# Decoder layer on one core: batches turned at the ends of steps, key norms ahead of batch norms, earlier up-weight splits, two heads by chunks

## The chip, the core and the metric

One core of a Trainium2 chip runs the whole layer in one launch. The metric is the device time of one execution in microseconds (us), as the median of several runs. Of the core's engines, PE multiplies matrices and transposes through an identity, DVE and ACT are the vector and the scalar engine, POOL is GpSimd, and SP issues nearly all transfers. Each engine works through its own list in order, and the lists meet in semaphores.

## The reference

```
x = layernorm(x + attention(x))            # 8 x 128 x 512; 32 heads, 8 key/value heads of 128, causal, distance bias
x = layernorm(x + cross_attention(x, ctx)) # 32 heads, keys and values from [ctx, x]; rms_norm on q and k
x = layernorm(x + ffn(x))                  # silu gate, hidden size 1376, tiled weights with low-rank additions
```

All numbers are float32.

## The kernel before

Each attention runs 64 steps: step `s` is key/value head `g = s // 8` and batch `b = s % 8`. The first attention is `first(g, b)` in every engine's code, the second `second(g, b)`; the last five steps of the second, with the start of the feed-forward in them, are `tail`. Every engine has its own `first`, `second` and `tail`, and the order of the calls in them is the order of that engine's instructions.

To keep float32 accuracy, every operand of a product is split in a high part (`..H`, made by ACT, `high`) and a low part (`..L`, made by DVE or POOL with a subtraction, `low`), and each product is three matmuls, as in `parts`.

A step is a pipeline over three steps. On PE in `second`: `scores(1, s)`; `weigh_values(1, s-2)`, which needs the split probabilities PH/PL; `project_kv(1, s+3)`, first half from the context, second half from x; `project_q_heads` of step s+3; `project_out(1, s)`, which needs the split outputs OH/OL of step s-2. Around it DVE takes the row maximum (`maximum`), ACT the exponentials (`exps`), POOL divides by the sums (`normalise`), DVE turns 32 x 32 blocks (pT), four transfers to DRAM and one back turn the rest (PT), ACT and DVE split it (`high_probs`, `low_probs`). Queries and keys go the same way (qkT, QKt); the keys are normed on POOL (kms, krs, kn) before DVE turns them in `turn_blocks_k`.

**The join.** Steps 61 to 63 of the first attention and the first steps of the second overlap: `crossing` calls `second` of step s-64 inside `first` of steps 61 to 65 (`JOIN = TAIL = 61`). A batch c of the first attention's result is there normalised (`norm_stats` on DVE, `norm_apply` on POOL: rstd by a power, then one pass over acc), turned by PE (`turn_norm`, four transposes) and split (`take_norm` on ACT and DVE), and the second attention's `project_kv` and `project_q_heads` of batch c wait for it (`dve_lnt`). NORM_TURN says at which step which batch is turned.

**The start.** SP loads the first query weights, four chunks of x, further weights, then four more chunks. ACT and DVE split each as it lands, and PE projects head 0 chunk by chunk, then head 1, then keys and values, then heads 2 and 3.

**The tail.** `split_wg(0)` and `(1)` split the up and gate weights (ACT wgH, DVE wgL, 1376 columns each), `split_b13` the low-rank factors (bb), `split_w2` the down weights. PE turns batches for the feed-forward (`turn_x2`) and goes on with `project_out` and `lora_in`.

Of the kernel before, what the change touches and what calls it, by code (L numbers as in the profile page):

```python
# [30 lines left out]
B = 8  # L31
# [23 lines left out]
NORM_TURN = ({STEPS - 4: 0, STEPS - 2: 2, STEPS - 1: 3}, {i: i + 4 for i in range(2)}, {i: i + 4 for i in (2, 3)})  # L55
# [47 lines left out]
def build(nc, t):  # L103
    with ExitStack() as top:
# [228 lines left out]
        def kv_one(g, b):  # L333

            return live(g, b, 3) and not (peeled(g) and B * g + b < -1)

        def kv_early(g, b):

            return peeled(g) and B * g + b in (-2, 0)
# [29 lines left out]
        def _(sp):  # L369
# [119 lines left out]
            for i in range(2 * NC):  # L489
                n, c = i // NC, i % NC  # L490
                cols = slice(n * HALF, (n + 1) * HALF)
                sp.dma_start(xraw[:, c, cols], t["xT"][c][:, cols]).then_inc(in_x[i], 16)
                if i == NC - 1:
                    load_q(0, 1)
                    load_kv(0)
                    load_q(0, 2)
                    load_q(0, 3)
# [30 lines left out]
        def _(pe):  # L528
# [21 lines left out]

            def project_q(g, b):
                gq, half, m = q_block(g, b)
                n = B * g + b + 4
                if half == 0:
                    pe.wait_ge(dve_wq if m < 2 else pool_wq, 2 * gq + m % 2 + 1)
                if peeled(g) and n in (4, 5, 6):
                    pe.wait_ge(dve_q[0], {4: 3, 5: 2, 6: 1}[n])
                elif not peeled(g) or n > 6:
                    pe.wait_ge(dve_q[0], n)
                for c in range(NC):  # L560
                    if peeled(g) and n in (0, 4):
# [190 lines left out]
            def first(g, b):  # L752
                s = B * g + b
                if live(g, b, 0):
                    scores(0, g, b)
                if first_turn(g, b):
                    turn_keys(g, b)
                if kv_early(g, b):
                    project_kv(0, g, b, 2)
                if live(g, b, -2) and not late_pv(g, b):  # L760
                    weigh_values(0, s - 2, b - 2)
                if q_live(0, g, b):
# [12 lines left out]

            def second(g, b):
                s = B * g + b
                if peeled(g) and s in NORM_TURN[1]:
                    turn_norm(NORM_TURN[1][s])
# [12 lines left out]
                if peeled(g) and s in NORM_TURN[2]:  # L792
                    turn_norm(NORM_TURN[2][s])
                if live(g, b, -2):
                    project_out(1, g, b)
# [48 lines left out]
        def _(act):  # L844
# [157 lines left out]
            def first(g, b):  # L1002
# [6 lines left out]
                if peeled(g) and s in NORM_TURN[0] and s > JOIN:  # L1009
                    take_norm(NORM_TURN[0][s])  # L1010
# [39 lines left out]
            def second(g, b):  # L1050
# [11 lines left out]
                if peeled(g) and s in NORM_TURN[1]:  # L1062
                    take_norm(NORM_TURN[1][s])
# [12 lines left out]
                if peeled(g) and s in NORM_TURN[2]:  # L1076
                    take_norm(NORM_TURN[2][s])
# [11 lines left out]
                if peeled(g) and s == TAIL - 2:  # L1089
# [3 lines left out]
                    split_wg(0)  # L1093

            def tail(g, b):
# [17 lines left out]
                if s == TAIL:  # L1113
                    split_wg(1)
                if s < TAIL + 2:
                    split_b13(s - TAIL)
# [11 lines left out]
            split_wq(0, 0)  # L1128
            def split_x(n):
                for c in range(NC):  # L1130
# [4 lines left out]
            split_x(0)  # L1135
            split_wq(0, 1)
            split_wkv(0)
            split_wq(0, 2)
            split_wq(0, 3)
            split_x(1)  # L1140
# [23 lines left out]
        def _(dve):  # L1164
# [188 lines left out]
            def first(g, b):  # L1353
# [24 lines left out]
                if peeled(g) and s in NORM_TURN[0] and s > JOIN:  # L1378
                    take_norm(NORM_TURN[0][s])
# [53 lines left out]
            def second(g, b):  # L1433
# [26 lines left out]
                if peeled(g) and s in NORM_TURN[1]:  # L1460
                    take_norm(NORM_TURN[1][s])
# [18 lines left out]
                if peeled(g) and s in NORM_TURN[2]:  # L1480
                    take_norm(NORM_TURN[2][s])
                if live(g, b, -2):
                    residual(1, g, b)
                if peeled(g) and STEPS - B <= s - 2 < TAIL - 3 and live(g, b, -2):
                    norm_stats(1, s - 2 - (STEPS - B))

            def tail(g, b):
# [3 lines left out]
                if s == STEPS - 1:  # L1491
                    lora_low(s - TAIL - 1)
                if s < STEPS:
                    maximum(g, b)
                if s > TAIL:
                    if s != STEPS - 1:
                        lora_low(s - TAIL - 1)
# [5 lines left out]
                if s == TAIL:  # L1503
                    norm_stats(1, 2)
                    split_wg(0)
# [4 lines left out]
                if s == TAIL + 1:  # L1510
                    split_wg(1)
# [4 lines left out]
                if s <= STEPS:  # L1516
                    take_xs(s - TAIL)
                    residual(1, g, b)
                else:
# [11 lines left out]
            def split_x(n):  # L1531
                for c in range(NC):
# [7 lines left out]
            split_x(0)  # L1540
            split_wq(0, 1)
            split_wkv(0)
            split_x(1)
# [27 lines left out]
        def _(pool):  # L1571
# [68 lines left out]
            def first(g, b):  # L1640
# [3 lines left out]
                if peeled(g) and LATE_SUM.start <= s < STEPS:  # L1644
# [11 lines left out]
                crossing(second, g, b)  # L1656

# [6 lines left out]
            def second(g, b):  # L1664
# [6 lines left out]
                if peeled(g) and 0 <= s < 3:  # L1671
                    norm_apply(0, s + 5)
# [130 lines left out]
```

## Time and profile before

| | us |
|---|---|
| runs shown: median (lowest to highest of 3) | 1380.79 (1380.02 to 1381.05) |
| profiled execution: time | 1381.78 |
| its span, first to last instruction | 1380.0 |
| PE busy in it | 1358.9 (98%) |
| DVE, ACT, POOL busy | 1061.0, 848.5, 594.6 |
| mean granted clock of PE, share of full | 0.998 |

Times inside the execution are counted from the span's first instruction; 1.8 us of the profiled time lie around the span. The profiled execution is 1.0 us over the median. The start of the program is at 0 to 25 us, the join at 530 to 625, the tail at 1250 to 1300, and the feed-forward follows to the end.

### The profile page before, as it was taken

The page shows a single profiled execution, that of the slowest core. Times are in us where ns is not written, and L with a number is a line of the kernel's source. Part 1 is how long each engine was busy: PE and PEld are TensorE (multiplying, and loading weights), DVE is VectorE, ACT ScalarE, POOL GpSimd, SP SyncE. Part 2 cuts the span into 40 slices and gives each one's busy share as a digit, 9 for nine tenths or more (in the row PEclk, how much of TensorE's full clock was granted, in tenths as well). Part 3 has the DMA queues.
Part 4 walks back from the last instruction along what each step waited for, and adds up shares of the span by engine and source line. Part 5 has one row for each costly group of instructions (what it writes and reads, how often), then busy time and mean ns, then how long its engine had stood idle before and what let it go on. Part 6 is the DMA issues. An engine that isn't in the chain of part 4 may idle for free.

```text
span 1380.0 us, 25912 instructions
## 1 busy us (share of the span) xinstructions
PE 1358.9 (98%) x7804; PEld 1193.4 (86%) x7804; DVE 1061.0 (77%) x1954; ACT 848.5 (61%) x2886; POOL 594.6 (43%) x945
## 2 busy tenths in 40 slices
PE   9999999999999999999999999999999999999998
PEld 7888888888888888888888888888888888888887
DVE  6777787878787878778777787776877877778888
ACT  6555564645455555567676676776766767666543
POOL 2232222313132235665454543544545545456865
PEclk9999999999999999999999999999999999999999
DMA  7353434344444453576677667666776667667101
GB/s 254 104 166 101 137 106 129 106 129 108 130 108 130 108 159 95 146 207 174 196 204 189 185 196 200 199 196 184 198 202 187 194 187 205 189 195 213 52 16 46
DMA packets 162952, 214.94 MB, mean 156 GB/s; under 512 B 18353, under 2 KB 115377, under 8 KB 162481
## 3 DMA queue, kind: packets, MB, share of 16 engines
q1 hardware_dynamic: 162864, 214.02, 54.7%
q8 instruction: 26, 0.43, 0.1%
q14 instruction: 62, 0.50, 0.1%
HBM read 133.73 MB, written 80.22 MB: 155 GB/s over the span
## 4 chain that ended last, share of the span: by engine, by line
PE 80%; DVE 6%; issue 4%; POOL 4%; DMA 3%; ACT 2%; SPq 1%; POOLq 0%; DVEq 0%; ACTq 0%
PE ps L662 21%; PE ps L587 17%; PE ps L548 12%; PE ps L565 10%; PE ps L647 9%; PE ps L621 6%; PE ps L614 2%; POOL pr L1592 1%; PE ps L714 1%; DMA turned_p<-pT 1%; PE ps L616 1%; ACT pr L928 1%; DVE junk L1230 1%; POOL acc L1599 1%; DVE PL L1166 1%
## 5 line engine op out<-in xcount | busy, mean ns | idle before, releaser
L1590 POOL TENSOR_TENSOR pr<-pr,rsum 128x128 f32<-128x128 f32 (+1 forms) x128 | 65.2, 510 | 669.8 <-DVE rsum L1275 669.8
L928 ACT ACTIVATE pr<-ps,nbias,qsc 128x256 f32<-128x256 f32 x256 | 141.1, 562 | 112.4 <-DVE nbias L1425 112.4
L662 PE MATMUL ps<-woH,OH 128*128 128x512 f32 x512 | 200.9, 392 | 2.0 <-DVE OL L1166 1.9
L662 PE MATMUL ps<-woL,OH 128*128 128x512 f32 x512 | 200.0, 391 | 0.0
L662 PE MATMUL ps<-woH,OL 128*128 128x512 f32 x512 | 199.3, 389 | 0.0
L1592 POOL TENSOR_SCALAR pr<-pr,rsum 128x128 f32<-128x128 f32 (+1 forms) x384 | 171.9, 464 | 0.0
L846 ACT ACTIVATE OH<-ps 128x512 fp32r<-128x512 f32 x128 | 76.8, 600 | 148.3 <-PE ps L647 148.3
L587 PE MATMUL ps<-wkH,xH 128*128 128x256 f32 x512 | 145.6, 284 | 0.0
L587 PE MATMUL ps<-wkH,xL 128*128 128x256 f32 x512 | 144.9, 283 | 0.0
L587 PE MATMUL ps<-wkL,xH 128*128 128x256 f32 x512 | 144.8, 283 | 0.0
L1017 ACT ACTIVATE pr<-sc_b,nmax 128x128 f32<-128x128 f32 x256 | 99.8, 391 | 61.5 <-DVE nmax L1366 61.4
L1166 DVE TENSOR_TENSOR PL<-PT,PH 128x512 fp32r<-128x512 f32 x186 | 136.7, 761 | 0.3 <-ACT PH L846 0.3
L1083 ACT ACTIVATE ps<-ps 128x128 f32<-128x128 f32 x256 | 67.8, 265 | 91.8 <-DVE qkT L1318 91.8
L1275 DVE RECIPROCAL rsum<-sums 128x4 f32<-128x4 f32 x128 | 22.8, 178 | 131.7 <-ACT pr L928 81.4
L846 ACT ACTIVATE PH<-PT 128x512 fp32r<-128x512 f32 x186 | 112.2, 646 | 9.8 <-DMA PT<-turned_p 9.6
L662 PEld LDWEIGHTS ps<-woH,OH 128*128 128x128 f32 x512 | 96.3, 188 | 21.8 <-DVE OL L1166 3.4
L662 PEld LDWEIGHTS ps<-woH,OL 128*128 128x128 f32 x512 | 96.2, 188 | 20.6
L662 PEld LDWEIGHTS ps<-woL,OH 128*128 128x128 f32 x512 | 96.4, 188 | 17.5
L1166 DVE TENSOR_TENSOR OL<-ps,OH 128x512 fp32r<-128x512 f32 x128 | 87.9, 687 | 21.2 <-ACT OH L846 21.2
L587 PEld LDWEIGHTS ps<-wkH,xH 128*128 128x128 f32 x512 | 98.0, 191 | 4.5 <-DVE wkL L1166 2.2
L565 PE MATMUL ps<-xH,wqH 128*128 128x512 f32 x256 | 100.3, 392 | 1.2 <-DVE xL L1166 0.9
L548 PE MATMUL ps<-wqH,xH 128*128 128x512 f32 x256 | 100.5, 393 | 0.0
(173 smaller groups left out, 4193.9 us busy)
## 6 DMA issues: line engine op xcount, KB each, us to landing
turned_p<-pT SPq DMA_DIRECT2D x244, 128.0 KB, 2.4
PT<-turned_p SPq DMA_DIRECT2D x61, 512.0 KB, 3.7
turned_qk<-qkT SPq DMA_DIRECT2D x256, 96.0 KB, 2.1
QKt<-turned_qk SPq DMA_DIRECT2D x64, 384.0 KB, 3.6
turned_p<-pT SPq DMA_DIRECT2D x256, 80.0 KB, 1.9
PT<-turned_p SPq DMA_DIRECT2D x64, 320.0 KB, 2.9
rawq<-in_wq SPq DMA_DIRECT2D x64, 256.0 KB, 3.4
rawko<-in_wo SPq DMA_DIRECT2D x64, 256.0 KB, 4.1
```

The costliest lines, as they stand in the source:

```text
L548: mm = pe.matmul(ps[:, B_P0, :], l, r, start=c == 0 and i == 0, stop=c == NC - 1 and i == 2)
L565: mm = pe.matmul(ps[:, q_bank(g, b), :], l, r, start=c == 0 and i == 0, stop=c == NC - 1 and i == 2)
L587: mm = pe.matmul(ps[:, B_P1, j * 2 * HD:(j + 1) * 2 * HD], l, r, start=c == 0 and i == 0, stop=c == NC - 1 and i == 2)
L621: mm = pe.matmul(out, l, r, start=i == 0, stop=i == 2)
L647: mm = pe.matmul(ps[:, B_O, :], l, r, start=j == 0 and i == 0, stop=j == a and i == 2)
L662: mm = pe.matmul(ps[:, B_Y, :], l, r, start=n == 0 and i == 0, stop=n == HPG - 1 and i == 2)
L846: return act.activation(out, src, ACT.Copy, scale=scale)
L928: x = act.activation(pr[:, h, :].rearrange("p (j k r) -> p k j r", j=2, k=4), keys, ACT.Exp, bias=nbias[:, h:h + 1], scale=qsc[:, b % 2, h ...
L1017: x = act.activation(pr[:, h, 0:S], sc_b[:, h * S:(h + 1) * S], ACT.Exp, bias=nmax[:, h:h + 1], accum_out=sums[:, h:h + 1])
L1083: x = act.activation(head, head, ACT.Square, accum_out=qss[:, h:h + 1])
L1166: return dve.tensor_tensor(out, src, f32(hi), ALU.subtract)
L1592: x = pool.tensor_scalar(pr[:, h, 0:n], pr[:, h, 0:n], rsum[:, h:h + 1], 1.0, ALU.mult, ALU.mult)
```

## The change

At the join, batches 2 to 7 are turned at the end of a `second` (steps -2 to 3), behind the projections and ahead of `project_out`, where before batches 2 and 3 were turned in `first` ahead of the crossing, 4 and 5 at the start of `second`, and 6 and 7 already there. `take_norm` follows on ACT and DVE. On POOL the pass of a batch's norm goes behind the key norm and the query scale of the step. In steps 1 and 2 of the second attention DVE splits the probabilities ahead of the turning of the keys. At the tail both up-weight splits stand earlier (on ACT both after step 59, on DVE at the ends of steps 59 and 60), the splits of bb one step later on ACT, and a step's `take_xs` and `residual` go to the next step, behind its maximum. At the start heads 0 and 1 are projected together, chunk by chunk, with the loads and splits in that order; the first keys and values follow head 2.

```diff
-NORM_TURN = ({STEPS - 4: 0, STEPS - 2: 2, STEPS - 1: 3}, {i: i + 4 for i in range(2)}, {i: i + 4 for i in (2, 3)})
+NORM_TURN = ({STEPS - 4: 0}, {i: i + 4 for i in range(-2, 4)})
...
-            return live(g, b, 3) and not (peeled(g) and B * g + b < -1)
+            return live(g, b, 3) and not (peeled(g) and B * g + b < -2)
...
-            return peeled(g) and B * g + b in (-2, 0)
+            return peeled(g) and B * g + b == 0
...
+                if i == 0:
+                    load_q(0, 1)
                 if i == NC - 1:
-                    load_q(0, 1)
+                    load_q(0, 2)
                     load_kv(0)
-                    load_q(0, 2)
                     load_q(0, 3)
...
+            def project_two_heads():
+                for c in range(NC):
+                    pe.wait_ge(dve_x, c + 1)
+                    for m in range(2):
+                        if c == 0:
+                            pe.wait_ge(dve_wq, m + 1)
+                        for i, (l, r) in enumerate(parts(wqH[:, m, c], wqL[:, m, c], xH[:, c, 0:HALF], xL[:, c, 0:HALF])):
+                            mm = pe.matmul(ps[:, q_bank(-1, m + NC), :], l, r, start=c == 0 and i == 0, stop=c == NC - 1 and i == 2)
+                        if c == NC - 1:
+                            mm.then_inc(q_done[0], 1)
@@ PE, second @@
-                if peeled(g) and s in NORM_TURN[2]:
-                    turn_norm(NORM_TURN[2][s])
+                if peeled(g) and s in NORM_TURN[1]:
+                    turn_norm(NORM_TURN[1][s])
                 if live(g, b, -2):
                     project_out(1, g, b)
@@ ACT, second, s == TAIL - 2 @@
                     split_wg(0)
+                    split_wg(1)
@@ ACT, tail @@
-                if s == TAIL:
-                    split_wg(1)
-                if s < TAIL + 2:
-                    split_b13(s - TAIL)
+                if TAIL < s < STEPS:
+                    split_b13(s - TAIL - 1)
@@ DVE, second @@
+                if peeled(g) and s in (1, 2):
+                    low_probs(1, s - 1)
                 if live(g, b, 3):
                     turn_blocks_k(g, b)
-                if live(g, b, -1):
+                if live(g, b, -1) and not (peeled(g) and s in (1, 2)):
                     low_probs(1, s - 1)
-                if peeled(g) and s in NORM_TURN[2]:
-                    take_norm(NORM_TURN[2][s])
+                if peeled(g) and s in NORM_TURN[1]:
+                    take_norm(NORM_TURN[1][s])
...
+                if peeled(g) and TAIL - 2 <= s < TAIL:
+                    split_wg(s - TAIL + 2)
@@ DVE, tail @@
+                if TAIL < s <= STEPS:
+                    take_xs(s - TAIL - 1)
                 if s > TAIL:
-                    if s != STEPS - 1:
-                        lora_low(s - TAIL - 1)
+                    lora_low(s - TAIL - 1)
+                if TAIL < s <= STEPS:
+                    residual(1, (s - 1) // B, (s - 1) % B)
+                if s > TAIL:
                     low_outputs(1, s - 2, b - 2)
@@ POOL, first @@
-                if peeled(g) and LATE_SUM.start <= s < STEPS:
+                if peeled(g) and LATE_SUM.start <= s < JOIN:
                     norm_apply(0, s - 3 - (STEPS - B))
...
                 crossing(second, g, b)
+                if peeled(g) and JOIN <= s < STEPS:
+                    norm_apply(0, s - 3 - (STEPS - B))
@@ POOL, second @@
-                if peeled(g) and 0 <= s < 3:
-                    norm_apply(0, s + 5)
...
                 if live(g, b, 2):
                     query_scale(g, b)
+                if peeled(g) and 0 <= s < 3:
+                    norm_apply(0, s + 5)
```

DVE at the join, step 1 of the second attention, before (ve ends the batch's statistics, xL is `take_norm`, QL the new values' low part, pT and qkT block turnings, kn the normed keys, PL0 and PL1 the low probabilities of step 0, nmax the next step's maximum):

```order
L1179 TENSOR_SCALAR ve<-mv 128x1
L1166 TENSOR_TENSOR xL<-ps,xH 128x4x128
L1166 TENSOR_TENSOR QL<-ps,QH 128x256
L1305 STREAM_TRANSPOSE pT<-pr 128x1024
L1318 STREAM_TRANSPOSE qkT<-ps 128x4x128
L1322 STREAM_TRANSPOSE qkT<-kn 128x4x64
L1166 TENSOR_TENSOR PL0<-PT,PH0 128x512
L1166 TENSOR_TENSOR PL1<-PT,PH1 128x512
L1420 TENSOR_REDUCE nmax<-ps 128x4
```

The same place now:

```order
L1188 TENSOR_SCALAR ve<-mv 128x1
L1175 TENSOR_TENSOR QL<-ps,QH 128x256
L1314 STREAM_TRANSPOSE pT<-pr 128x1024
L1327 STREAM_TRANSPOSE qkT<-ps 128x4x128
L1175 TENSOR_TENSOR PL0<-PT,PH0 128x512
L1175 TENSOR_TENSOR PL1<-PT,PH1 128x512
L1331 STREAM_TRANSPOSE qkT<-kn 128x4x64
L1175 TENSOR_TENSOR xL<-ps,xH 128x4x128
L1427 TENSOR_REDUCE nmax<-ps 128x4
```

PL0 and PL1 have passed the turning of kn, and xL has gone from ahead of pT to behind it.

POOL in the same step, before (pr is `normalise`, rstd and acc the batch norm, kms, krs and kn the key norm, qsc the query scale):

```order
L1590 TENSOR_TENSOR pr<-pr,rsum 128x256
L1592 TENSOR_SCALAR pr<-pr,rsum 128x256 x3
L1597 TENSOR_TENSOR rstd<-ve,mhalf 128x1
L1599 TENSOR_SCALAR acc<-acc,mv,rstd 128x512
L1676 TENSOR_TENSOR kms<-kss,eps 128x2
L1678 TENSOR_TENSOR krs<-kms,mhalf 128x2
L1681 TENSOR_TENSOR kn<-kraw,krs 128x256
L1662 TENSOR_TENSOR qsc<-qms,mhalf 128x4
```

and now:

```order
L1599 TENSOR_TENSOR pr<-pr,rsum 128x256
L1601 TENSOR_SCALAR pr<-pr,rsum 128x256 x3
L1685 TENSOR_TENSOR kms<-kss,eps 128x2
L1687 TENSOR_TENSOR krs<-kms,mhalf 128x2
L1690 TENSOR_TENSOR kn<-kraw,krs 128x256
L1673 TENSOR_TENSOR qsc<-qms,mhalf 128x4
L1606 TENSOR_TENSOR rstd<-ve,mhalf 128x1
L1608 TENSOR_SCALAR acc<-acc,mv,rstd 128x512
```

The key norm and the query scale have passed the batch norm.

DVE at the end of step 59 and in step 60, before (nmax and nbias are `maximum` of step 60, OL the low outputs of step 58):

```order
L1179 TENSOR_SCALAR ve<-mv 128x1
L1420 TENSOR_REDUCE nmax<-ps 128x4
L1425 TENSOR_TENSOR nbias<-nmax,qsc 128x4
L1166 TENSOR_TENSOR QL<-QKt,QH 128x4x128
L1338 SCALAR_TENSOR_TENSOR KHL<-QKt,qkw,KHL 128x256
L1431 TENSOR_SCALAR qms<-qss 128x4
L1275 RECIPROCAL rsum<-sums 128x4
L1166 TENSOR_TENSOR OL<-ps,OH 128x512
```

and now:

```order
L1188 TENSOR_SCALAR ve<-mv 128x1
L1175 TENSOR_TENSOR wgL<-wraw,wgH 128x1376
L1427 TENSOR_REDUCE nmax<-ps 128x4
L1432 TENSOR_TENSOR nbias<-nmax,qsc 128x4
L1175 TENSOR_TENSOR QL<-QKt,QH 128x4x128
L1347 SCALAR_TENSOR_TENSOR KHL<-QKt,qkw,KHL 128x256
L1438 TENSOR_SCALAR qms<-qss 128x4
L1284 RECIPROCAL rsum<-sums 128x4
L1175 TENSOR_TENSOR OL<-ps,OH 128x512
```

The first wgL has come in ahead of the maximum of step 60; the second stands likewise at the end of step 60, ahead of the low outputs of step 59.

## Rows read from the trace of the kernel before

**Rows 1.** The page, part 1: busy time of each engine, share, instructions.

```profile
PE 1358.9 (98%) x7804; PEld 1193.4 (86%) x7804; DVE 1061.0 (77%) x1954; ACT 848.5 (61%) x2886; POOL 594.6 (43%) x945
```

**Rows 2.** Waits of PE, whole span: line waited for, total us, times, longest.

```profile
PE ps L647 <- DVE PL L1166: 6.3, 9, 1.9
```

**Rows 3.** Timeline of PE at the join: start, us, instruction [idle before <-releaser].

```profile
586.18 0.66 PE L672 MATMUL ps<-ident,acc 128*128 128x128 f32 x4 [0.67 <-POOL acc L1599]
...
597.77 0.28 PE L621 MATMUL ps<-KHL,QL 128*128 128x256 f32 x1
599.90 0.47 PE L647 MATMUL ps<-PH,QH 128*128 128x512 f32 x1 [1.86 <-DVE PL L1166]
...
601.52 0.52 PE L647 MATMUL ps<-PH,QH 128*128 128x512 f32 x1 [0.68 <-DVE PL L1166]
...
602.70 0.41 PE L587 MATMUL ps<-wkH,cH 128*128 128x256 f32 x1
...
605.04 0.39 PE L587 MATMUL ps<-wkH,cL 128*128 128x256 f32 x1
...
605.39 0.28 PE L587 MATMUL ps<-wkL,xH 128*128 128x256 f32 x1
...
606.47 0.28 PE L587 MATMUL ps<-wkL,xH 128*128 128x256 f32 x1
```

**Rows 4.** Windows: length, busy (count) of PE, PEld, DVE, ACT, POOL, PEclk, DMA, GB/s.

```profile
602.00:605.00 3.00, 3.00 (x14) 2.81 (x13) 2.64 (x6) 2.17 (x8) 0.60 (x1) 0.50 0.55 180
```

**Rows 5.** Timeline of DVE at the join.

```profile
595.54 0.67 DVE L1318 STREAM_TRANSPOSE qkT<-ps 128x512 f32<-128x512 f32 x1
598.74 0.45 DVE L1322 STREAM_TRANSPOSE qkT<-kn 128x256 f32<-128x256 f32 x1 [2.52 <-POOL kn L1681]
599.11 2.36 DVE L1166 TENSOR_TENSOR PL<-PT,PH 128x512 fp32r<-128x512 f32 x2
```

**Rows 6.** Timeline of POOL at the join.

```profile
592.95 1.39 POOL L1592 TENSOR_SCALAR pr<-pr,rsum 128x256 f32<-128x256 f32 x3
...
594.98 2.07 POOL L1599 TENSOR_SCALAR acc<-acc,mv,rstd 128x512 f32<-128x512 f32 x1
...
598.09 0.61 POOL L1681 TENSOR_TENSOR kn<-kraw,krs 128x256 f32<-128x256 f32 x1
```

**Rows 7.** Timeline of ACT at the join.

```profile
594.78 1.15 ACT L846 ACTIVATE PH<-PT 128x512 fp32r<-128x512 f32 x2 [1.17 <-DMA PT<-turned_p]
```

**Rows 8.** DVE's line L1166, 598 to 604 us: count, min/median/max ns.

```profile
L1166 DVE TENSOR_TENSOR PL<-PT,PH x2: 649/1218/1786, 599.1 to 599.7; 128x512 fp32r<-128x512 f32 x2
```

**Rows 9.** Timeline of DVE at the tail.

```profile
1254.47 1.22 DVE L1420 TENSOR_REDUCE nmax<-ps 128x4 f32<-128x1024 f32 x1
...
1258.73 0.69 DVE L1166 TENSOR_TENSOR OL<-ps,OH 128x512 fp32r<-128x512 f32 x1 [0.31 <-ACT OH L846]
...
1266.12 0.69 DVE L1166 TENSOR_TENSOR OL<-ps,OH 128x512 fp32r<-128x512 f32 x1 [1.10 <-ACT OH L846]
...
1270.49 1.58 DVE L1166 TENSOR_TENSOR wgL<-wraw,wgH 128x1376 fp32r<-128x1376 f32 x1
```

**Rows 10.** Timeline of PE at the tail: project_out (L662), weigh_values (L647).

```profile
1259.74 0.39 PE L662 MATMUL ps<-woH,OH 128*128 128x512 f32 x1
...
1272.89 0.47 PE L647 MATMUL ps<-PH,QH 128*128 128x512 f32 x1 [0.46 <-DVE PL L1166]
...
1277.88 0.50 PE L662 MATMUL ps<-woH,OH 128*128 128x512 f32 x1 [0.83 <-DVE OL L1166]
...
1286.43 0.50 PE L662 MATMUL ps<-woH,OH 128*128 128x512 f32 x1 [0.40 <-DVE OL L1166]
```

**Rows 11.** Timelines of DVE (first row) and PE at the start.

```profile
7.35 0.69 DVE L1166 TENSOR_TENSOR xL<-acc,xH 128x512 fp32r<-128x512 f32 x1 [0.38 <-ACT xH L846]
...
12.50 0.39 PE L565 MATMUL ps<-xH,wqL 128*128 128x512 f32 x1
12.73 0.28 PE L587 MATMUL ps<-wkH,xH 128*128 128x256 f32 x1
```

More of the change, by code:

```diff
@@ L560, in project_q @@
                 for c in range(NC):
-                    if peeled(g) and n in (0, 4):
+                    if peeled(g) and n == 4:
                         pe.wait_ge(dve_x, NC * half + c + 1)
@@ L761, in first @@
                     weigh_values(0, s - 2, b - 2)
-                if q_live(0, g, b):
+                if peeled(g) and s == -NC:
+                    project_two_heads()
+                elif q_live(0, g, b) and not (peeled(g) and s == 1 - NC):
                     project_q(g, b)
@@ L777, in second @@
                 s = B * g + b
-                if peeled(g) and s in NORM_TURN[1]:
-                    turn_norm(NORM_TURN[1][s])
                 if live(g, b, 0):
@@ L1008, in first @@
                     high_outputs(0, s - 2, b - 2)
-                if peeled(g) and s in NORM_TURN[0] and s > JOIN:
-                    take_norm(NORM_TURN[0][s])
                 if kv_early(g, b):
@@ L1061, in second @@
                     high_queries_keys(g, b)
-                if peeled(g) and s in NORM_TURN[1]:
-                    take_norm(NORM_TURN[1][s])
                 if live(g, b, -2):
@@ L1126, in tail, with split_x @@
                     lora_high(X2_LATE - 1)
-            split_wq(0, 0)
-            def split_x(n):
-                for c in range(NC):
+            def split_x(n, first, last):
+                for c in range(first, last):
                     cols = slice(n * HALF, (n + 1) * HALF)
@@ L1133, in split_x @@
                     high(xH[:, c, cols], xraw[:, c, cols]).then_inc(act_x, 1)
-            split_x(0)
+            split_wq(0, 0)
+            split_x(0, 0, 1)
             split_wq(0, 1)
+            split_x(0, 1, NC)
+            split_wq(0, 2)
             split_wkv(0)
-            split_wq(0, 2)
             split_wq(0, 3)
-            split_x(1)
+            split_x(1, 0, NC)
             steps(act, first, second, tail)
@@ L1377, in first @@
                     low_outputs(0, s - 2, b - 2)
-                if peeled(g) and s in NORM_TURN[0] and s > JOIN:
-                    take_norm(NORM_TURN[0][s])
                 if first_turn(g, b):
@@ L1459, in second @@
                     low_outputs(1, s - 2, b - 2)
-                if peeled(g) and s in NORM_TURN[1]:
-                    take_norm(NORM_TURN[1][s])
                 if live(g, b, 1) and (b in (2, 5) or (peeled(g) and s == 0)):
@@ L1475, in second @@
                     split_wkv(w + 1)
+                if peeled(g) and s in (1, 2):
+                    low_probs(1, s - 1)
                 if live(g, b, 3):
                     turn_blocks_k(g, b)
-                if live(g, b, -1):
+                if live(g, b, -1) and not (peeled(g) and s in (1, 2)):
                     low_probs(1, s - 1)
-                if peeled(g) and s in NORM_TURN[2]:
-                    take_norm(NORM_TURN[2][s])
+                if peeled(g) and s in NORM_TURN[1]:
+                    take_norm(NORM_TURN[1][s])
                 if live(g, b, -2):
@@ L1490, in tail @@
                     low_outputs(1, s - 2, b - 2)
-                if s == STEPS - 1:
-                    lora_low(s - TAIL - 1)
                 if s < STEPS:
                     maximum(g, b)
+                if TAIL < s <= STEPS:
+                    take_xs(s - TAIL - 1)
                 if s > TAIL:
-                    if s != STEPS - 1:
-                        lora_low(s - TAIL - 1)
+                    lora_low(s - TAIL - 1)
+                if TAIL < s <= STEPS:
+                    residual(1, (s - 1) // B, (s - 1) % B)
+                if s > TAIL:
                     low_outputs(1, s - 2, b - 2)
@@ L1504, in tail @@
                     norm_stats(1, 2)
-                    split_wg(0)
                 if s >= STEPS - 1 and s <= STEPS:
@@ L1509, in tail @@
                     inverse_sums(1, s)
-                if s == TAIL + 1:
-                    split_wg(1)
                 if s - 1 < STEPS:
@@ L1515, in tail @@
                     norm_stats(1, s - 3 - (STEPS - B))
-                if s <= STEPS:
+                if s == STEPS:
                     take_xs(s - TAIL)
                     residual(1, g, b)
-                else:
+                elif s > STEPS:
                     gated(0, 0)
@@ L1529, in tail, with split_x @@
                     lora_two(0, 1)
-            def split_x(n):
-                for c in range(NC):
+            def split_x(n, first, last):
+                for c in range(first, last):
                     cols = slice(n * HALF, (n + 1) * HALF)
@@ L1539, in _ @@
             split_wq(0, 0)
-            split_x(0)
+            split_x(0, 0, 1)
             split_wq(0, 1)
+            split_x(0, 1, NC)
             split_wkv(0)
-            split_x(1)
+            split_x(1, 0, NC)
             dve.wait_ge(lows_ok, 4)
```

## Prediction

> **What bounds the kernel now.** The page's first part comes first: PE is busy for 1358.9 of 1380.0 us [rows 1]. The change takes no matmul away and adds none, so at most the 21 us in which PE stands idle, and the time in which it runs slowly, can be won. The view of PE's waits names the releasers: 6.3 us go to PL, the low probabilities, the longest single wait 1.9 [rows 2]. The timeline of PE then shows where. The largest place is the join. There the last score matmul of step 1 starts at 597.77 and its successor, the first value matmul of step 0, at 599.90; the second half follows at 601.52, and both wait for PL [rows 3]. Right behind it the matmuls of `project_kv` start 0.21 us apart (twelve from 602.70 to 605.04) where the same shape a little later starts every 0.12 (ten from 605.39 to 606.47) [rows 3]: the granted clock is at 0.50 there, that is 1.2 instead of 2.4 GHz [rows 4]. A fourth loss stands at 586.18, where PE waits for POOL's pass over acc before it can turn batch 5 [rows 3]. The tail has smaller gaps [rows 10], the start one.
>
> **The join.** Price of the waits by starts: 0.12 after 597.77 the next matmul was due, at 597.89, and came 2.01 later; the idle column says 1.86, so a stop costs about 0.15 more than its idle time. The second, 0.68, costs 0.83, the one at 586.18, 0.67, costs 0.82 [rows 3]. The slow clock costs 12 x (0.213 - 0.12) = 1.1 on `project_kv`, and six value matmuls' worth of it before: from 601.52 to 602.70 three matmuls of 512 columns took 1.18, where 0.23 each, as from 12.50 to 12.73 [rows 11], makes 0.69, so 0.5. Sum: 0.82 + 2.01 + 0.83 + 1.6 = 5.3 us.
>
> Does it go? PL0 started at 599.11 because DVE stood for 2.52 us in front of the turning of kn; POOL had made kn last, behind the 2.07 us pass over acc [rows 5, 6]. PH had been there at 594.78 + 1.15 = 595.93, and DVE free at 596.21 [rows 5, 7]. With PL ahead of kn, DVE can start PL0 at 596.21 even if nothing else moves, and at 0.65 each [rows 8] finish at 596.9 and 597.5. PE wants them at 597.89 and 598.6, or, without the wait at 586.18, at 597.1 and 597.8. What precedes PL moves too: xL (about 0.65, as the PL) leaves the place ahead of pT, and the step's maximum starts about 0.8 earlier, as its scores do. So no wait is left, with 0.2 to 1 us to spare, and without a stop of 3 us the clock has no reason to fall that the rows show: the stop at 586.18 alone was not followed by a slower clock. Bounds: -5.3 if all goes; if PL takes the longer 1.79 [rows 8] twice, 596.2 + 3.6 = 599.8 against 597.8, and 2 us and perhaps the slow clock (1.6) come back, -1.7. I take -5.3: where PL will stand, POOL is at the key norm, with small operands as kn's, and the short PL is the nearer row.
>
> That longer PL is where a rule speaks against the change. One of the two PL took 649 ns, the other 1786, beside POOL's subtraction of output weights [rows 8]. The Trainium skill (SBUF — State Buffer, section "SBUF: two separate sides") has DVE and POOL contend for one port pair, held for a whole instruction, so that the loser waits for its end. The long PL agrees with that. By the rule a PL that meets the pass over acc, now behind kn, would stand for up to its 2.07 us, and the sum for the join would be about -3.3 instead of -5.3, 1377.4 for the kernel.
>
> The six moved turnings cost PE the same four transposes each. What changes is the slack. A batch turned at the end of `second` is first used after twelve `project_out` matmuls (2.7), the scores (1.4), at least one PV product (0.7) and the first half of `project_kv` (12 x 0.12 = 1.4): 6.2 us, from spacings of 0.23 and 0.12 [rows 3, 11]. In them ACT's copy and DVE's xL, some 0.65 each, must be done, and xL stands behind the turning of kn. kn comes out at least 2.07 earlier than before [rows 6], so xL has some 3 us to spare. On POOL the pass over acc is later by the key norm, 597.05 to 598.70 [rows 6], and the query scale, which I put at 1.0, some 2.7 together; for batch 5 it ended just before 586.18 and is now due a whole set of scores, keys and queries later (1.4 + 2.9 + 2.7 = 7.0, less the 0.8 won), so 3.5 us remain. Cost: nothing; if that cover went, PE would stop in each of six steps.
>
> **The start.** Head 1 ended at 12.73 [rows 11]. Now heads 0 and 1 share each chunk, six matmuls of 0.23. The weights of head 1 are loaded, and split on ACT and DVE, in the place of chunk 1, which moves the chunk to the slot of the next: its low part then ends where chunk 2's did, at 7.35 + 0.69 = 8.04. From there 18 matmuls are left, 18 x 0.228 = 4.1: 12.2, provided a new chunk is there every 6 x 0.228 = 1.37 us; they came every 0.38 + 0.69 = 1.07 [rows 11]. That is -0.5. If the slow landing belongs to the chunks and not to the time, the weights land sooner, up to -1.0. If the second head's weights come late, 0. Keys and values behind head 2 cost nothing: they are next used after head 3. I take -0.5.
>
> **The tail.** The first wgL takes 1.58 [rows 9] and now stands ahead of the maximum of step 60. DVE had no idle time there, so nmax (1254.47), the exponentials, OH and with them OL of step 58 all move by about 1.5: OL ends at 1258.73 + 0.69 + 1.5 = 1260.9, but PE reaches its `project_out` at 1259.74 [rows 9, 10]. That is a new stop of 1.2 us. The second wgL stands in front of the next OL, where DVE had 1.10 idle [rows 9]; 1.5 more with PE 1.2 later leaves OL 0.7 late, another 0.7, and the next maximum, behind that OL, brings about 0.3 at the next scores. On the other side, the wgL at 1270.49 [rows 9] and ACT's work on wgH and bb there leave; with them go idle times of 0.46, 0.83 and 0.40 [rows 10], each with 0.15 more: 2.1. Last, the second bb, at most about the 1.58 of a wgL of as many columns, now runs on ACT directly ahead of the down weights and delays what waits behind, the next tt and OH: 0 to 0.8, since some of it falls in idle time. Sum: 1.2 + 0.7 + 0.3 - 2.1 + 0.4 = +0.5; I take +0.4, with -2.1 (the new stops don't come) and +1.5 (a queue on DVE that is longer by xsL and `residual` ahead of OL in two steps) as ends.
>
> **The sum.** Against the profiled 1381.78: -5.3 - 0.5 + 0.4 = -5.4, so 1376.4. That execution is 1.0 above the median, so the median goes from 1380.79 to **1375.4**.
>
> **Rivals.**
> *The splits pay.* The tail's stops of 2.1 vanish and the new ones stay away, if DVE comes to step 60 earlier than the row says: 1380.8 - 5.3 - 0.5 - 2.1 = 1372.9. Against it: OL of step 58 ended 0.3 us before PE wanted it [rows 9, 10].
> *The tail is dearer.* Its new stops of 1.2 and 0.7 are close together, and a fall of the clock costs 1.6 as at the join: 1377.0. Against it: single stops of 0.8 had none.
> *The join gives back half.* PL meets POOL as in the long row: 2.07 of the 5.3 stay, with half of the slow clock, 0.8: -2.5 in all, 1378.3, within 0.2%. For it: the 1786 ns; against it: its place ahead of the pass over acc. The rule of the Trainium skill above (SBUF — State Buffer) leads here too, short of the clock.
> *The batches come late.* POOL finishes a batch after PE wants to turn it. It decides once the pass is later than reckoned by over 3.5 us, and then costs PE that excess in each of six steps; from 1.4 each it eats the gain and 2.8 more: 1384 or above, slower. Against it: POOL is free for several us in each step.
> *The reorder does not act at the join.* It would if PH set the time; it was there at 595.93 [rows 7].
>
> **How the numbers follow.** A measurement of this kernel can tell about 0.2%, 2.8 us, from no change. Chances: forecast (1374.2 to 1376.7) 0.55; splits pay 0.13; dearer tail 0.15; join half, with the reorder not acting, 0.11; late batches 0.06. Faster by over 0.2%: 0.55 + 0.13 + 0.15 = 0.83; within: 0.11; slower: 0.06. The range reaches from 1372.9 to 1378.0; it leaves out the last two rivals.
>
> **What would show it.** Right: at the join no wait of PE for PL, no turning that waits for acc, granted clock 1.00 throughout; DVE's PL pair ahead of the turning of kn, ended before the value matmuls. At the start head 1's last matmul near 12.2. At the tail a new wait of `project_out` of step 60 for OL, about 1.2, and smaller ones in the next two steps. Wrong: a wait of PE in front of `project_kv`'s second half or of a turning, a second stretch at clock 0.5, or a tail without the new stop.

## The result and the profile after

| | before | after |
|---|---|---|
| median of 20 runs on one chip (lowest to highest), us | 1381.45 (1379.79 to 1385.51) | 1378.06 (1375.71 to 1380.72) |
| ratio, 95% interval | | 0.9971 (0.9965 to 0.9978) |
| profiled execution: time, span, us | 1381.78, 1380.0 | 1375.96, 1374.0 |

The change wins 3.4 us by the medians, 4.0 (3.0 to 4.8) by the ratio; forecast were 5.4. The profiled pair shows 6.0, since the profile after is one of the quickest of its 20 runs. Line numbers are 7 to 13 higher than before in what follows; L560 is `project_two_heads`.

The page after, part 1 [rows 1], and then the first rows of PE's waits in the whole span [rows 2]:

```profile
PE 1356.9 (99%) x7804; PEld 1192.5 (87%) x7804; DVE 1061.6 (77%) x1954; ACT 849.9 (62%) x2886; POOL 596.9 (43%) x945
```
```profile
PE ps L675 <- DVE OL L1175: 3.5, 6, 1.1
PE ps L660 <- DVE PL L1175: 2.7, 5, 0.7
```

The waits for PL have fallen from 6.3 to 2.7 us, and OL, in the tail, now leads the list. There is no row for acc: no turning of a batch waits for it.

The join after, step 1 of the second attention: timelines of DVE, POOL and ACT [rows 5 to 7], then of PE [rows 3], then a window over it with the clock in the last column but two [rows 4].

```profile
593.64 1.25 DVE L1175 TENSOR_TENSOR PL<-PT,PH 128x512 fp32r<-128x512 f32 x2
594.81 0.44 DVE L1331 STREAM_TRANSPOSE qkT<-kn 128x256 f32<-128x256 f32 x1
```
```profile
592.89 0.62 POOL L1690 TENSOR_TENSOR kn<-kraw,krs 128x256 f32<-128x256 f32 x1
...
595.41 2.08 POOL L1608 TENSOR_SCALAR acc<-acc,mv,rstd 128x512 f32<-128x512 f32 x1
```
```profile
592.06 1.15 ACT L859 ACTIVATE PH<-PT 128x512 fp32r<-128x512 f32 x2 [1.45 <-DMA PT<-turned_p]
```
```profile
595.73 0.28 PE L634 MATMUL ps<-KHL,QL 128*128 128x256 f32 x1
595.85 0.40 PE L660 MATMUL ps<-PH,QH 128*128 128x512 f32 x1
```
```profile
595.00:605.00 10.00, 10.00 (x63) 8.89 (x62) 9.66 (x17) 8.45 (x24) 9.01 (x11) 1.00 0.49 127
```

The value matmul follows the scores after 0.12 us, the pair of PL is over at 594.89, and the clock stays full. The first PL ends at 594.29, 1.56 ahead of PE. The two PL take 0.65 each again, beside POOL's small operations.

The tail after: DVE [rows 9], then PE [rows 10].

```profile
1247.90 1.58 DVE L1175 TENSOR_TENSOR wgL<-wraw,wgH 128x1376 fp32r<-128x1376 f32 x1
1249.40 1.22 DVE L1427 TENSOR_REDUCE nmax<-ps 128x4 f32<-128x1024 f32 x1
...
1253.67 0.69 DVE L1175 TENSOR_TENSOR OL<-ps,OH 128x512 fp32r<-128x512 f32 x1 [0.31 <-ACT OH L859]
```
```profile
1254.42 0.50 PE L675 MATMUL ps<-woH,OH 128*128 128x512 f32 x1 [1.08 <-DVE OL L1175]
1262.11 0.50 PE L675 MATMUL ps<-woH,OH 128*128 128x512 f32 x1 [0.53 <-DVE OL L1175]
...
1271.24 0.50 PE L675 MATMUL ps<-woH,OH 128*128 128x512 f32 x1 [0.28 <-DVE OL L1175]
1279.96 0.50 PE L675 MATMUL ps<-woH,OH 128*128 128x512 f32 x1 [0.54 <-DVE OL L1175]
1287.55 0.50 PE L675 MATMUL ps<-woH,OH 128*128 128x512 f32 x1 [0.54 <-DVE OL L1175]
```

The new stops stand where they were forecast, 1.08 and 0.53 idle (with 0.15 each: 1.23 and 0.68). But three more waits for OL follow, where the old ones were to leave. The last of them stands where the kernel before had none; there DVE waits 0.92 for ACT's tt, takes `residual` behind it, which the change moved there from ahead of tt, and OL only then, though OH was done at 1286.33 (ACT, then DVE):

```profile
1285.72 0.61 ACT L859 ACTIVATE OH<-ps 128x512 fp32r<-128x512 f32 x1
```
```profile
1285.88 0.29 DVE L1202 SCALAR_TENSOR_TENSOR tt<-ps,tt 64x128 fp32r<-64x128 f32 x1 [0.92 <-ACT tt L859]
1286.21 0.69 DVE L1278 TENSOR_TENSOR acc<-ps,acc 128x512 f32<-128x512 f32 x1
1286.82 0.68 DVE L1175 TENSOR_TENSOR OL<-ps,OH 128x512 fp32r<-128x512 f32 x1
```

The start after, PE [rows 11]: head 1's last matmul stands at 12.09 instead of 12.50.

```profile
12.09 0.39 PE L560 MATMUL ps<-xH,wqL 128*128 128x512 f32 x1
```

### The profile page after: what moved, and what is told of

It is laid out like the page before. It is cut to its first block, busy times and chain, and to the rows that moved or that the text cites. A ratio compares the mean times of both kernels' runs of the same rounds, so it can differ in the third digit from the quotient of the medians.

```text
span 1374.0 us, 25912 instructions
## 1 busy us (share of the span) xinstructions
PE 1356.9 (99%) x7804; PEld 1192.5 (87%) x7804; DVE 1061.6 (77%) x1954; ACT 849.9 (62%) x2886; POOL 596.9 (43%) x945
## 4 chain that ended last, share of the span: by engine, by line
PE 87%; DVE 6%; POOL 2%; issue 2%; ACT 2%; DMA 1%; SPq 0%; POOLq 0%; DVEq 0%; ACTq 0%
PE ps L675 23%; PE ps L600 18%; PE ps L549 12%; PE ps L578 11%; PE ps L660 9%; PE ps L634 6%; PE ps L627 3%; PE ps L727 1%; PE ps L629 1%; DVE junk L1239 1%; DVE PL L1175 1%; POOL pr L1601 1%; DMA turned_p<-pT 1%; ACT pr L941 0%; PE ps L757 0%
## 5 line engine op out<-in xcount | busy, mean ns | idle before, releaser
L549 PE MATMUL ps<-wqL,xH 128*128 128x512 f32 x256 | 100.4, 392 | 0.0
```

Source lines behind the costliest of these rows:

```text
L549: mm = pe.matmul(ps[:, B_P0, :], l, r, start=c == 0 and i == 0, stop=c == NC - 1 and i == 2)
```

## Experiments

Each run left a profile, so the fourteen profiles can be compared stretch by stretch. The marks are PE's first value matmuls of a step: **start** ends at step 0 of the first attention, **join** goes from its step 63 to step 4 of the second, **tail** from step 58 to step 63 of the second. Steps 0 to 55 of the first attention are called its body; what follows the join up to the tail is 604.4 to 604.5 us in all of them. QKt is the transfer that is issued at the join between 582 and 589 us; "packet" is the one of queue 8 beside it (below).

| kernel | start | join | tail | QKt: us to landing | packet begins after QKt's issue, lasts |
|---|---|---|---|---|---|
| before | 37.15 | 63.58 | 44.46 | 3.2 | +3.0, 1.4 |
| before again | 37.37 | 63.31 | 43.80 | 3.2 | +3.2, 1.1 |
| tail alone | 37.44 | 63.56 | 46.45 | 2.9 | +3.3, 1.4 |
| start alone | 36.75 | 63.53 | 44.55 | 3.4 | +3.7, 0.9 |
| PL alone | 37.14 | 60.79 | 43.66 | 3.2 | +3.1, 1.1 |
| after | 36.75 | 58.18 | 45.08 | 3.9 | +0.8, 1.5 |
| after again | 37.32 | 58.66 | 45.25 | 4.7 | +1.0, 2.4 |
| join alone | 37.44 | 59.92 | 43.64 | 6.0 | +1.1, 2.9 |
| without the tail part | 38.34 | 59.77 | 44.41 | 5.9 | +1.1, 2.7 |
| split in the gap | 37.19 | 60.13 | 45.03 | 6.1 | +1.0, 3.1 |
| join without PL | 37.52 | 58.18 | 43.74 | 4.2 | +0.8, 1.4 |
| exponentials first | 36.76 | 58.54 | 45.12 | 5.4 | +1.2, 2.5 |
| code shifted | 38.87 | 58.19 | 45.43 | 3.0 | -4.0, 1.3 |
| three orders more | 37.07 | 58.55 | 44.24 | 5.4 | +1.1, 2.3 |

**After again** (no edit).

> The changed kernel again, for a second profile of it. Theory A (the profile's gain is the change's): profiled span within 1 us of 1374.0, the join without a wait for PL and at clock 1.00, the tail with the stops of project_out of steps 60 and 61 for OL (1.08 and 0.53 idle); median 5 to 6 us under the kernel before. Rival B (the first profile of the changed kernel was one of its lucky executions, and other pieces vary from one execution to the next): span 1375.5 to 1377, the added time lying in the first attention's waits for PL (about 0.7 each) or at the start, not at the join or the tail; median 3.5 to 4 us under the kernel before.

Ratio 0.9968 (0.9955 to 0.9981), span 1376.0. Rival B has it in the main: no wait at the join, the same two stops in the tail (1.08, 0.53), but 0.57 more at the start and 0.5 more in the body. Against it, the join is 0.5 longer as well.

**Before again** (no edit).

> The kernel before again, for a second profile of it. Theory A: span within 1 us of 1380.0, with the same 2.0 us wait for PL at 599.9 of the first profile and the clock at half right behind it. Rival B (the slow clock at the join is one execution's accident, worth 1.6): the wait for PL is there and the clock stays full, span about 1378.4. Ratio 1.000.

Ratio 1.0005 (0.9997 to 1.0014), span 1380.1. Both had a part. The wait for PL at the join is there within a hundredth, and the clock stayed full; but a wait for PL one step later, which the first profile doesn't have, took most of that back (PE's timeline):

```profile
601.00 0.47 PE L647 MATMUL ps<-PH,QH 128*128 128x512 f32 x1 [1.87 <-DVE PL L1166]
602.62 0.50 PE L647 MATMUL ps<-PH,QH 128*128 128x512 f32 x1 [0.68 <-DVE PL L1166]
614.70 0.47 PE L647 MATMUL ps<-PH,QH 128*128 128x512 f32 x1 [0.87 <-DVE PL L1166]
```

**The parts alone**: the diff's lines on NORM_TURN, `take_norm`, `norm_apply` and `low_probs` (join), on `split_wg`, `split_b13`, `take_xs` and `residual` (tail), on the loads, `project_two_heads` and `split_x` (start).

> The kernel before with the join's part of the change alone (turnings at the ends of steps, batch norms behind key norms, PL ahead of the turning of kn in two steps). Theory A (the parts add, and the join is 5.3): profiled span 1380.0 - 5.3 = 1374.7, no wait for PL and clock 1.00 between 590 and 610; median 1376. Rival C (the join gives only its waits, 3.7, since the slow clock does not come in every execution of the kernel before): median 3.7 under the kernel before, span 1376.3 or less where the clock happens to fall in the profile of before.

Ratio 0.9967 (0.9954 to 0.9980): the join's part is the whole gain of the change. Its stretch is 59.92, 3.7 under the profile of before, where theory A wanted 5.3 and no wait for PL. Short waits came in place of the long one (PE's timeline), and ACT stood 2.22 us in front of QKt (ACT's):

```profile
598.21 0.47 PE L647 MATMUL ps<-PH,QH 128*128 128x512 f32 x1 [0.35 <-DVE PL L1160]
606.56 0.50 PE L662 MATMUL ps<-woH,OH 128*128 128x512 f32 x1 [0.66 <-DVE OL L1160]
```
```profile
590.12 0.63 ACT L844 ACTIVATE QH<-QKt 128x512 fp32r<-128x512 f32 x1 [2.22 <-DMA QKt<-turned_qk]
```

> The kernel before with the tail's part of the change alone (both up-weight splits earlier, bb later on ACT, take_xs and residual one step later). Theory A: +0.4 to +0.7 us, from a stop of project_out of step 60 for OL (1.08 idle) and of step 61 (0.53 idle), with the first attention and the join as in the kernel before. Rival D (the tail's splits pay once the join's wait is left in): -2.1.

Ratio 1.0009 (1.0000 to 1.0017), so 0 to 2.3 us dearer. The two stops for OL came as expected (1.08, 0.54), a third was dearer than either, and two of 0.54 follow as in the changed kernel. ACT's queue explains the third: in step 62 it splits QKt ahead of OH, and QKt came late (ACT's timeline, then PE's).

```profile
1281.27 0.63 ACT L846 ACTIVATE QH<-QKt 128x512 fp32r<-128x512 f32 x1 [3.09 <-DMA QKt<-turned_qk]
...
1282.21 0.57 ACT L846 ACTIVATE OH<-ps 128x512 fp32r<-128x512 f32 x1
```
```profile
1283.56 0.50 PE L662 MATMUL ps<-woH,OH 128*128 128x512 f32 x1 [1.63 <-DVE OL L1165]
```

> The kernel before with the start's part of the change alone. Theory A: head 1's last matmul at 12.1 to 12.7 instead of 12.5 to 12.8, so -0.4 us, and nothing after it. Rival F: the weights of head 1, now ahead of chunk 1 in the queue, delay the chunks by as much as they bring, 0. Either is within the measurement's 0.2%; the place of the last matmul of head 1 tells them apart.

Ratio 0.9998 (0.9989 to 1.0007). Head 1 ended at 12.09, as in the first profile after. Whether the chunks pay is open: over all profiles the new start is 36.75 to 38.87 (mean of eight 37.38), the old one 37.14 to 37.52 (mean of six 37.34). In the two longest new ones the clock's last rise to full in the start comes at 10.2 and 12.0 us, in all others at 4.5 to 7.6.

**Without the tail part** (the changed kernel with the tail's lines as before).

> The changed kernel with the tail as in the kernel before (join and start changed). Theory A (the parts add; the tail's part costs 0.4 to 0.7): 0.6 us under the changed kernel, no stop of project_out of step 60 for OL, the old waits for PL (0.46) and OL (0.83 and 0.40) there again. Rival: the tail's part pays, +1 to +2 us over the changed kernel.

Ratio 0.9972 (0.9961 to 0.9984), no different from the changed kernel; in the profile the tail is 44.41 against 45.08 and 45.25. The medians can't resolve it, the stretch agrees with theory A.

**The split in the gap.**

```diff
+                if peeled(g) and s == TAIL - 1:
+                    split_wg(0)
                 if live(g, b, 0):
                     inverse_sums(1, s)
...
-                if peeled(g) and TAIL - 2 <= s < TAIL:
-                    split_wg(s - TAIL + 2)
+                if peeled(g) and s == TAIL - 1:
+                    split_wg(1)
```

> The changed kernel with the first low split of the up weights (wgL) taken from ahead of step 60's maximum on DVE to ahead of the reciprocal of the sums in the same step, where DVE stood idle for 1.29 us; the second wgL stays ahead of OL of step 59. Theory A (the 1.24 stop is the split ahead of the maximum): the stop of project_out of step 60 is gone, that of step 61 is 0.3 to 0.7; 1.0 to 1.3 us under the changed kernel, tail 0.5 under that of the kernel before. Rival: the split of 1.58 overruns the idle 1.29 and OL's 0.31 and step 60 still stops, 0.3 or more, with the rest of the gain lost in step 61: within 0.5 of the changed kernel.

Ratio 0.9971 (0.9962 to 0.9980), tail 45.03: nothing won. The stop of step 60 is gone, as theory A has it, that of step 61 is 0.53; but step 62 stopped for 1.66 behind a late QKt, as with the tail alone. The view of the transfers from 582 to 590 us shows such a late one at the join of the same execution (queue, packets, MB, share of 16 engines; then KB and us to landing):

```profile
q8 instruction: 1, 0.02, 2.4%
...
QKt<-turned_qk SPq DMA_DIRECT2D x1, 384.0 KB, 6.1
```

2.4% of 16 engines in 8 us is one engine for 3.1 us. That is the packet of the table, 16,384 bytes of code. The same view of before has it with 1.1%, and QKt in 3.2.

**PL alone** (of the kernel before, only the order of `low_probs` and `turn_blocks_k` in steps 1 and 2).

> The kernel before with one edit: in steps 1 and 2 of the second attention DVE splits the low probabilities (PL) ahead of the turning of kn. Theory A (PL behind kn is the wait): the waits of 1.86 and 0.68 for PL in step 1 are gone, the one of 0.67 for acc ahead of a turning stays; -2.8, and -4.4 where the clock falls in the kernel before. Rival E (PL ahead delays kn and xL on DVE, and the keys or the batch come late in their place): -1 or less, with a new wait of PE for xL or of ACT for qkT between 600 and 610.

Ratio 0.9973 (0.9958 to 0.9987), join 60.79: 2.8 under before. Up to the value matmuls of step 1 it is 4.4 shorter (24.99 against 29.43), waits and slow clock, as theory A has it; 1.6 of that is lost again in the steps behind, where PE waits 0.41 for OL and 0.67 for PL. The turning still waits for acc (PE's timeline):

```profile
585.85 0.66 PE L672 MATMUL ps<-ident,acc 128*128 128x128 f32 x4 [0.67 <-POOL acc L1601]
```

This run also has PL beside POOL's pass over acc, in the old order of POOL (POOL's timeline, then DVE's). The first PL runs wholly inside the pass and takes 0.65, the second 0.69, and the pass takes 2.07 as in the kernel before without PL beside it [rows 6]:

```profile
594.65 2.07 POOL L1601 TENSOR_SCALAR acc<-acc,mv,rstd 128x512 f32<-128x512 f32 x1
```
```profile
595.81 1.26 DVE L1166 TENSOR_TENSOR PL<-PT,PH 128x512 fp32r<-128x512 f32 x2
```

**The join without PL** (all of its part but those two lines).

> The kernel before with the join's part of the change but without the DVE edit: the turnings at the ends of steps and POOL's batch norms behind the key norms, while PL stays behind the turning of kn. Theory A (two edits that stand in for each other: POOL makes kn 2.5 us earlier, so DVE no longer waits in front of kn, and PL is only the turning of kn, 0.37, later than in the changed kernel): the waits for PL in step 1 are 0.9 to 1.3 us in all with a late QKt, 0 to 0.4 with an early one; the join's stretch 58.5 to 60.7, 3 to 4 us under the kernel before. Rival K (PL ahead of kn is what counts, as in the run with that edit alone): the wait of some 2 us for PL is there, stretch 61.5 to 63, at most 2 us under the kernel before.

Ratio 0.9966 (0.9956 to 0.9976), join 58.18 without a wait, 0.3 below theory A's range; rival K falls. The two orders stand in for each other. With POOL's key norm ahead of its pass over acc, kn is there before DVE asks, and PL behind it is still in time, the first one 1.06 ahead of PE (POOL's timeline, then DVE's):

```profile
594.32 0.62 POOL L1671 TENSOR_TENSOR kn<-kraw,krs 128x256 f32<-128x256 f32 x1
...
596.58 2.08 POOL L1589 TENSOR_SCALAR acc<-acc,mv,rstd 128x512 f32<-128x512 f32 x1
```
```profile
595.08 0.40 DVE L1316 STREAM_TRANSPOSE qkT<-kn 128x256 f32<-128x256 f32 x1
595.41 1.25 DVE L1160 TENSOR_TENSOR PL<-PT,PH 128x512 fp32r<-128x512 f32 x2
```

**Exponentials first** (the changed kernel; on DVE `low_queries_keys` moves likewise).

```diff
-                if live(g, b, 1) and b not in (2, 5) and not (peeled(g) and s in (-1, 0)):
+                if live(g, b, 1) and b not in (2, 5) and not (peeled(g) and s in (-1, 0, 1)):
                     high_queries_keys(g, b)
                 if live(g, b, 0):
                     exps(g, b)
+                if peeled(g) and s == 1:
+                    high_queries_keys(g, b)
```

> The changed kernel with one order more: in step 1 of the second attention ACT takes the exponentials ahead of the split of QKt (QH and KHL), and DVE the low part of QKt behind the reciprocal and the batch's statistics. So far the transfer QKt of that step landed 2.9 to 3.4 us after its issue in the kernels with the old turnings and 3.9 to 6.1 us in those with the moved ones, and where it was late, ACT stood in front of QH with the exponentials behind it, and PL and OL were late for PE (0.56 and 0.66 idle). Theory A (the missing part of the join's gain is this queue on ACT): the stretch from the last value matmuls of the first attention to step 4 of the second is 58.2 to 58.5 us instead of 58.2 to 60.1, with no wait for PL at 597, however late QKt lands; 0.8 us under the changed kernel. Rival G (the late QKt itself, which the scores of step 2 need, is the limit): the wait goes to the scores, and nothing is won.

QKt took 5.4 us, and yet there is no wait for PL and the join is 58.54: ACT took QKt at 590.01, behind the exponentials. In four kernels with this order on ACT as it was, 4.7 to 6.1 us of QKt went with 58.66 to 60.13. Rival G falls. The ratio is 0.9979 (0.9970 to 0.9988), so the medians show none of it.

**Code shifted** (the changed kernel, PE).

```diff
+                if peeled(g) and STEPS - B <= s < JOIN:
+                    for _ in range(16):
+                        pe.wait_ge(id_ok, 1)
                 crossing(second, g, b)
```

> The changed kernel with 80 more waits on a semaphore long reached, in PE's steps 56 to 60 of the first attention (16 in each, ahead of project_out; they are 40 instructions). They do no work; they move PE's code. In every profile so far with the moved turnings a 16 KB packet of instruction code (queue 8) begins 0.8 to 1.2 us after the issue of QKt at the join and takes 1.5 to 3.1 us, and QKt lands with it or later; with the old turnings it begins 3 us after the issue and QKt is in. Theory H (PE's code places the packet, and the packet holds QKt back): the packet begins some 3 us earlier, before QKt is issued, and QKt lands in 3.0 to 3.6 us; no wait for PL and OL at the join, whose stretch is 58.2 to 58.6; the waits themselves may cost 0 to 2 us between 520 and 575. Rival I (the moved turnings delay QKt by themselves, and the packet is only there): QKt still takes 4 to 6 us.

Theory H: the packet begins 4.0 us ahead of QKt's issue, QKt lands in 3.0 us, and the join is 58.19 without a wait for PL or OL. Nothing but PE's code was changed. Ratio 0.9967 (0.9956 to 0.9978). The span of 1376.8 is not better, mostly because of this execution's start (38.87). It is one profile.

**Three orders more** (exponentials first, the split in the gap, and on ACT's tail):

```diff
-                if TAIL < s < STEPS - 1:
-                    high_queries_keys(g, b)
                 high_outputs(1, s - 2, b - 2)
+                if TAIL < s < STEPS - 1:
+                    high_queries_keys(g, b)
```

> The changed kernel with three orders more: ACT's exponentials ahead of QKt in step 1 (as in the run before); the first wgL on DVE ahead of the reciprocal of step 60 instead of ahead of its maximum; and in step 62 ACT splits OH ahead of QH and KHL, which wait there for their QKt by up to 3.4 us (PE's project_out of that step waited 1.66 for OL then). Theory A (the stops are queues on DVE and ACT): project_out of step 60 stops for 0.2 or less, of step 62 for 0.6 or less, tail stretch 43.5 instead of 45.1, join 58.2 to 58.5; 1.5 to 2.5 us under the changed kernel, some 6 under the kernel before. Rival J (the stop only moves on, as it did from step 60 to step 62): tail 44.5 to 45, under 1 us won.

Ratio 0.9955 (0.9941 to 0.9968), median 1375.92 against 1381.2 of before: the fastest of the study, though its interval still touches that of the changed kernel. The stop of step 60 is gone, that of step 61 is 0.53 as in the changed kernel, a wait for PL of 0.63 is new, and step 62 stops for 0.54 (PE's tail):

```profile
1261.38 0.50 PE L675 MATMUL ps<-woH,OH 128*128 128x512 f32 x1 [0.53 <-DVE OL L1177]
1267.42 0.47 PE L660 MATMUL ps<-PH,QH 128*128 128x512 f32 x1 [0.63 <-DVE PL L1177]
1271.11 0.50 PE L675 MATMUL ps<-woH,OH 128*128 128x512 f32 x1 [0.54 <-DVE OL L1177]
```

The tail is 44.24, 0.9 better, between the theories; that is what the old tail takes, 43.64 to 44.55.

## Why the prediction was right, and where it was not

The direction and the place held: faster, by the join, by under half a per cent. The size was too large: 1375.4 was forecast and 1378.06 measured, just above the upper end of the range (1378.0); the kernel before came out 0.66 higher than in the runs that the forecast started from (1381.45 against 1380.79).

**The join**, forecast -5.3. The first pair of profiles gave 63.58 to 58.18, -5.4. Over four profiles with the old order and five with the full new one the means are 63.50 and 59.33, so **-4.2**: this term was mis-sized by 1.1. The step that failed is "no wait is left, with 0.2 to 1 us to spare", read off one execution. PL did have 1.56 to spare. But the exponentials of the step before hang on QKt, by ACT's order, and the moved turnings put PE's code packet beside that transfer. In the run with the split in the gap the exponentials began at 589.97 against 587.25 in the profile after; less the 0.56 by which that whole execution was behind at step 63, they were 2.16 late, which is 0.60 over the spare 1.56, and PE waited 0.56 for PL and 0.66 for OL. "With PL ahead of kn ... even if nothing else moves" held (2.8 without the rest), but it was not needed in the execution profiled without it, where the join is 58.18 as well and QKt took 4.2. There PL had 1.06 to spare instead of 1.56, so a QKt as late as with the split in the gap would cost some 0.5 more without it (an estimate: 2.16 late, less 1.06, against 0.60). What of the rest is due to the turnings and what to POOL's order was not run apart.

**The slow clock**, 1.6 of the 5.3, was a true cost of the profiled execution, not of every one: the clock fell to half in three of four profiles with the old join. "Without a stop of 3 us the clock has no reason to fall" held at the join, where it never fell in the ten profiles with a new order there. As a condition it is too strong: without the tail part the clock fell at 529.0, behind a single stop with 1.73 idle.

**The six turnings at the ends of steps**: no turning waited for acc, as forecast. That moving them also moves PE's code was not in the working at all.

**The start**, forecast -0.5, gave -0.6 in three of eight profiles and nothing on average: how late the clock may rise was not in the term. Without the two profiles in which it rose late the mean is 36.97, -0.4; whether the new start has a part in the late rise stays open. The body of the first attention behind it is 0.8 shorter in the mean (470.36 of eight profiles against 471.14 of six), which no step of the prediction has; its waits for PL differ from one execution to the next, and whether the start does it stays open.

**The tail**, forecast +0.4. Both new stops came to 0.03. The step that failed is the 2.1 of old stops that were to leave. The wait of `project_out` of step 63 stayed, 0.37 to 0.56 in the profiles with the old tail and 0.53 or 0.54 with the new one. Step 64 has one of 0.54 in all seven profiles with the tail's moved lines and in none of the seven without: OL stands on DVE behind tt and `residual`. The prediction had such a queue as one end of its range and not in its sum. No run moved `residual` alone, and ACT's bb and w2H stand ahead of tt in that step, so what share each has stays open. Step 62 depends on QKt, and a late one made its wait 1.63. Means of the stretch: 45.47 over five profiles with the new tail, 44.04 over seven with the old, **+1.4**.

The sum by means is 0.0 - 0.8 - 4.2 + 1.4 = -3.6, against 3.4 and 4.0 measured. Steps 55 to 63 of the first attention, which no mark covers, are 0.2 shorter in the mean of nine profiles with moved turnings than of five without (76.9 against 77.1).

**The rivals.** "The tail is dearer" came nearest, by another mechanism than the clock. "The join gives back half" had its price wrong, and in the changed kernel PL is over before the pass over acc starts at 595.41. Where they did meet, with PL alone, PL took 0.65 and 0.69 beside the pass of 2.07. By the rule on the port pair (the Trainium skill, SBUF — State Buffer, section "SBUF: two separate sides") PL would have waited for the pass to end; the trace does not agree there, and the measurement decides. What made one PL 1.79 long beside POOL's subtraction of weights stays open. "Batches late" and "the reorder does not act" are out.

## To carry to other kernels

A profile is one execution: of a wait that hangs on a transfer, ask how late that transfer can be, and look at a second profile of the same kernel before a margin under 2 us is counted as safe. Compare stretches between fixed marks rather than spans; parts of 1 us show there which medians of 10 runs can't resolve. And where an engine takes in order, put what waits for a transfer behind what does not.

## What the runs showed of the hardware

Code can compete with data. The packets of queue 8 are 16,384 bytes each. In eight profiles one began 0.8 to 1.2 us after the issue of a 384 KB transfer, and the transfer landed in 3.9 to 6.1 us, on the whole the later the longer the packet (1.4 to 3.1 us); in the six where the packet began 3.0 to 3.7 us after the issue, or 4 us ahead of it, it landed in 2.9 to 3.4. Forty more instructions on PE, all ahead of the join, moved the packet, and the landing went back to 3.0; that is one profile. The next step's QKt takes 2.8 to 4.8 with no packet of queue 8 beside it, so a landing of 4 us alone does not tell of one. The Trainium skill (Runtime: NRT & Kernel Launch, section "Instruction fetch mechanics") has the engines' code streamed in blocks of 16 KiB by a DMA queue of the sequencer's own, mostly hidden. The size and the queue agree with the trace; hidden it was for PE itself, which has no wait between 575 and 625 us in the profile after, but not for the transfer beside it.

The clock does not answer a stop of PE in the same way each time. Nine stops with 1.71 to 1.89 us idle came before or at the join in the fourteen profiles; behind five of them the granted clock fell to 0.5, that is 1.2 GHz, behind four it stayed at 1.00. One pair is the wait for PL of the two profiles of before, with 1.86 and 1.87 us idle.
